# Two pair layers on one core: statistics on two engines and begun sooner, projections by row pairs, one store on another queue, one root straight from the statistics

### Which function is being tuned?

```python
# layer 0, on v = _gn(x)
a = sigmoid((v @ Wa1 + ba1) * (v @ Wa2 + ba2))        # 512x512x16, b likewise with Wb1, Wb2
z = einsum('bikc,bkjc->bijc', a, b)
x = x + sigmoid(v @ Wg + bg) * ((_ln(z) * ln2_g + ln2_b) @ Wz + bz)
# layer 1, on v = _gn(x)
xn = _layernorm(v, ln1_w, ln1_b)                      # over the 128 channels of each point
h = (xn @ pi_w.T + pi_b) * sigmoid(xn @ gi_w.T + gi_b) * mask
# two triangle products of the quarters of h give y (64 channels)
x = x + (yn @ po_w.T + po_b) * sigmoid(yn @ go_w.T + go_b)   # yn = _layernorm(y)
```

### What does the change do?

The small weight loads are issued by two engines in turn, and the first two chunks of `x` for stage 1 behind them, ahead of the preparation's end. In stage 1 ScalarE takes the sum and the sum of squares of 6 of the 32 channel groups, and VectorE the statistics of the other 26; behind the last chunk stage 1 issues the first six loads of stage 2. Stage 2 rounds and subtracts two rows (1024 elements) in one instruction, with three PSUM slots of two rows and one instead of two buffers for the products, six groups to a loop body instead of eight, and a Sigmoid of one column ahead of the loop. Stage 4 issues the stores of `x1` from ScalarE instead of from the queue that loads. In stage 5 ScalarE's root reads the statistics directly, with scale and bias, and the instruction of VectorE that made the variance is gone; a Sigmoid of one column stands ahead of the loop.

```diff
@@ -86,9 +86,15 @@
         with nc.Block() as block:
             @block.sync
             def _(sp):
-                for dst, src in loads:
+                for dst, src in loads[0::2]:
                     sp.dma_start(dst, src).then_inc(loaded, 16)
+                load_ahead(sp)
                 sp.wait_ge(loaded, 16 * len(loads))
+
+            @block.scalar
+            def _(act):
+                for dst, src in loads[1::2]:
+                    act.dma_start(dst, src).then_inc(loaded, 16)
...
-def stage1_statistics(nc, K, x, N):
-
-    T = 128
+def stage1_statistics(nc, K, W, x, N, ahead):
+
+    T, BY_ACT = 128, 6
+    BY_DVE = 32 - BY_ACT
     chunks = N * N // P // T
     x_v = x.rearrange("(p n t) c -> n p t c", p=P, t=T)
     with ExitStack() as stack:
         s = Scope(nc, stack, "s1")
         xt = s.sbuf("xt", [P, 2, T, P])
-        stats = s.sbuf("stats", [P, 32, chunks, 6])
-        mv = s.sbuf("mv", [P, 32, 2])
-        square = s.sbuf("square", [P, 32])
+        loaded = s.sems("loaded", 2)
+
+        def load(sp, r, u):
+            sp.dma_start(xt[:, u, :, :], x_v[bass.ds(r * 2 + u, 1)].rearrange("a p t c -> p (a t) c")).then_inc(loaded[u], 16)
+
+        def load_ahead(sp):
+            for u in range(2):
+                load(sp, 0, u)
+
+        prepare(nc, K, W, load_ahead)
+        stats = s.sbuf("stats", [P, BY_DVE, chunks, 6])
+        unused = s.sbuf("unused", [P, BY_ACT, T * 4], BF16), s.psum("unused_ps", [P, BY_ACT, T * 4])
+        sums, total = s.sbuf("sums", [P, 2, BY_ACT, chunks]), s.sbuf("total", [P, 2, BY_ACT])
+        mv = s.sbuf("mv", [P, BY_DVE, 2])
+        square = s.sbuf("square", [P, BY_DVE])
         wide = s.sbuf("wide", [P, 2, 32, 4])
         moments = s.psum("moments", [P, 2])
-        loaded = s.sems("loaded", 2)
         used, aggregated, wide_ready, moments_ready = s.sem("used"), s.sem("aggregated"), s.sem("wide_ready"), s.sem("moments_ready")
+        summed, reduced = s.sem("summed"), s.sem("reduced")
...
             @block.sync
             def _(sp):
-                with sp.Fori(0, chunks // 2) as r:
+                with sp.Fori(0, chunks // 2 - 1) as r:
                     for u in range(2):
                         sp.wait_ge(used, r * 2 + (u + 1))
-                        sp.dma_start(xt[:, u, :, :], x_v[bass.ds(r * 2 + u, 1)].rearrange("a p t c -> p (a t) c")).then_inc(loaded[u], 16)
+                        sp.wait_ge(summed, r * 2 + (u + 1))
+                        load(sp, r + 1, u)
+                for k in range(ahead.GROUPS):
+                    ahead.load(sp, 0, k)
 
             @block.vector
             def _(dve):
-                dve.sem_inc(used, 2)
                 with dve.Fori(0, chunks // 2) as r:
                     for u in range(2):
                         dve.wait_ge(loaded[u], r * 16 + 16)
-                        for g in range(32):
+                        for g in range(BY_DVE):
                             last = dve.bn_stats(stats[:, g, bass.ds(r * 2 + u, 1), :].rearrange("p a s -> p (a s)"),
                                                 xt[:, u, :, 4 * g:4 * g + 4])
                         last.then_inc(used, 1)
...
+                dve.wait_ge(summed, chunks)
+                dve.tensor_reduce(total[:], sums[:], AX.X, ALU.add).then_inc(reduced, 1)
...
+                def chunk(r, u):
+                    act.wait_ge(loaded[u], r * 16 + 16)
+                    if not isinstance(r, int) or r or u:
+                        act.wait_ge(summed, r * 2 + u)
+                    for g in range(BY_ACT):
+                        for m, func in enumerate((ACT.Identity, ACT.Square)):
+                            last = act.activation(unused[m][:, g, :].rearrange("p (t c) -> p t c", c=4),
+                                                  xt[:, u, :, 4 * (BY_DVE + g):4 * (BY_DVE + g) + 4], func,
+                                                  accum_out=sums[:, m, g, bass.ds(r * 2 + u, 1)])
+                    last.then_inc(summed, 1)
+
+                for u in range(2):
+                    chunk(0, u)
+                with act.Fori(1, chunks // 2) as r:
+                    for u in range(2):
+                        chunk(r, u)
...
+def gates_input(nc, stack, x, N):
+
+    s = Scope(nc, stack, "s2in")
+    e = Input()
+    e.U, e.GROUPS = 4, 6
+    CB = N // P
     x_v = x.rearrange("(i p q) c -> p i q c", q=CB, p=P)
+    e.xt = s.sbuf("xt", [P, e.GROUPS, e.U, CB, P])
+    e.loaded = s.sems("loaded", e.GROUPS)
+
+    def load(sp, r, k):
+        sp.dma_start(e.xt[:, k, :, :, :], x_v[:, bass.ds((r * e.GROUPS + k) * e.U, e.U)]).then_inc(e.loaded[k], 16)
+
+    e.load = load
+    return e
...
-        high, low = s.sbuf("high", [P, 4, U, N], FP16), s.sbuf("low", [P, 4, U, N], FP16)
+        high, low = s.sbuf("high", [P, GROUPS, U, N], FP16), s.sbuf("low", [P, GROUPS, U, N], FP16)
         first, gate = s.sbuf("first", [P, 2, N]), s.sbuf("gate", [P, 2, N])
-        ab = s.sbuf("ab", [P, 2, 4, N])
-        bias = s.sbuf("bias", [P, 2])
-        x_ps = s.psum("x_ps", [P, U, BANK])
-        p_ps = s.psum("p_ps", [P, 2, 2, BANK])
-        loaded, stored = s.sems("loaded", GROUPS), s.sems("stored", 2)
+        ab = s.sbuf("ab", [P, 2, 3, N])
+        bias, bias_gate = s.sbuf("bias", [P, 2]), s.sbuf("bias_gate", [P, 1])
+        x_ps = s.psum("x_ps", [P, SLOTS, 2, BANK])
+        p_ps = s.psum("p_ps", [P, 2, BANK])
...
+                pe.sem_inc(done, 2 * GROUPS)
+
+                def turn(r, g, h):
+
+                    k, n = g % GROUPS, (2 * g + h) % SLOTS
+                    if h == 0:
+                        pe.wait_ge(loaded[k], (r + g // GROUPS) * 16 + 16)
+                    pe.wait_ge(rest_ready, r * PAIRS + (2 * g + h + 1))
+                    for j in range(2):
+                        for q in range(CB):
+                            last = pe.transpose(x_ps[:, n, j, q * P:(q + 1) * P], xt[:, k, 2 * h + j, q, :], K.ident[:])
                     last.then_inc(turned, 1)
 
                 def product(r, g, m):
-                    pe.wait_ge(rest_ready, r * BODY + (U * g + U + U))
-                    pe.wait_ge(gated, r * GROUPS + (g + 1))
+                    pe.wait_ge(rest_ready, r * PAIRS + (2 * g + 2 + SLOTS))
+                    if m == 0:
+                        pe.wait_ge(opened, r * GROUPS + (g + 1))
+                    else:
+                        pe.wait_ge(gated, r * GROUPS + (g + 2))
                     half = slice(32 * m, 32 * m + 32)
                     for weights, part, start, stop in ((K.Wab_high, high, True, False), (K.Wab_low, high, False, False),
                                                        (K.Wab_high, low, False, True)):
                         for j in range(U):
-                            last = pe.matmul(p_ps[32 * j:32 * j + 32, g % 2, m, 0:N], weights[:, half], part[:, g % 4, j, :],
+                            last = pe.matmul(p_ps[32 * j:32 * j + 32, m, 0:N], weights[:, half], part[:, g % GROUPS, j, :],
                                              start=start, stop=stop)
                     last.then_inc(done, 1)
 
...
+                def step(r, g, end=None):
+                    for h in range(2):
+                        if end is None or g + 2 < end:
+                            turn(r, g + 2, h)
+                        if end is None or g + 1 < end:
+                            product(r, g + 1, h)
...
+                act.sem_inc(opened, 1)
+
+                def round_high(r, g, h):
+                    act.wait_ge(turned, r * PAIRS + (2 * g + h + 1))
+                    if h == 0:
+                        act.wait_ge(done, r * PAIRS + (2 * g + 2))
+                    act.activation(high[:, g % GROUPS, 2 * h:2 * h + 2, :], x_ps[:, (2 * g + h) % SLOTS, :, 0:N], ACT.Copy,
+                                   scale=K.gn_scale[:]).then_inc(rounded, 1)
 
                 def open_first(r, g):
-                    act.wait_ge(done, r * (2 * GROUPS) + (2 * g + 1 + 8))
+                    act.wait_ge(done, r * PAIRS + (2 * g + 1 + 2 * GROUPS))
                     act.wait_ge(gated, r * GROUPS + (g + 1))
-                    act.activation(first[:, g % 2, :], p_ps[:, g % 2, 0, 0:N], ACT.Identity, bias=bias[:, 0:1]).then_inc(opened, 1)
+                    act.activation(first[:, g % 2, :], p_ps[:, 0, 0:N], ACT.Identity, bias=bias[:, 0:1]).then_inc(opened, 1)
...
+                def step(r, g, end=None):
                     sigmoid(r, g)
+                    if end is None or g + 3 < end:
+                        round_high(r, g + 3, 0)
+                    if end is None or g + 2 < end:
+                        open_first(r, g + 2)
+                    if end is None or g + 3 < end:
+                        round_high(r, g + 3, 1)
 
                 for g in range(2):
-                    for j in range(U):
-                        round_high(0, g, j)
+                    for h in range(2):
+                        round_high(0, g, h)
```

(141 more changed lines are left out.)

62 lines of the change are left out of this document (31 added, 31 removed).

### What does the profiler show before the change?

The page is one execution under the profiler, slowest core; times in us unless marked ns, Lnnn a source line. Parts: engine busy times, 40 slices in busy tenths (PEclk is TensorE's granted clock), DMA queues, the critical chain, the costliest instruction groups (busy, mean ns, idle before and its releaser), DMA issues. The chain is left out here.

```text
span 4945.9 us, 90448 instructions
## 1 busy us (share of the span) xinstructions
PE 4032.7 (82%) x26438; PEld 2225.3 (45%) x26438; DVE 4055.3 (82%) x5836; ACT 3362.1 (68%) x4752; POOL 2672.1 (54%) x1428
## 2 busy tenths in 40 slices
PE   0004898794699999969999999979999987888888
PEld 0002555452355555535555555545554433444444
DVE  4888888778788887779999999967779997777777
ACT  0004999754577777658888888856667776888887
POOL 0000000085577777747777777763324426888887
PEclk9999999997799999979999999999999998999999
DMA  7996889653999999969998898876668859999999
GB/s 273 369 382 255 319 321 331 238 175 118 297 360 367 361 355 347 340 227 310 314 313 307 313 314 311 311 248 227 229 229 296 303 207 346 407 404 403 403 403 365
DMA packets 700450, 1532.72 MB, mean 310 GB/s; under 512 B 32800, under 2 KB 50656, under 8 KB 697952
## 3 DMA queue, kind: packets, MB, share of 16 engines
q1 hardware_dynamic: 632800, 1397.68, 79.9%
q10 hardware_dynamic: 67584, 134.23, 7.0%
HBM read 1009.59 MB, written 522.19 MB: 310 GB/s over the span
## 5 line engine op out<-in xcount | busy, mean ns | idle before, releaser
L1654 POOL TENSOR_TENSOR s_oT<-s_gated,s_x1t 128x1024 f32<-128x1024 f32 x256 | 689.2, 2697 | 222.9 <-DVE s_gated L1573 217.9
L888 POOL TENSOR_TENSOR s_x1T<-s_gz,s_xT 128x512 f32<-128x512 f32 x512 | 651.5, 1273 | 204.1 <-DVE s_gz L854 202.2
L1029 POOL TENSOR_TENSOR s_low<-s_xc,s_high 128x1024 f16<-128x1024 f32 x256 | 547.6, 2139 | 257.2 <-ACT s_high L992 257.1
L1331 PE MATMUL s_y_ps<-s_ab 128*128 128x512 f16 x3072 | 678.4, 379 | 1.8 <-DVE s_ab L1402 1.8
L795 PE MATMUL s_g_ps<-s_xT,s_Wg 128*128 128x512 f32 x1024 | 523.8, 593 | 0.0
L854 DVE SCALAR_TENSOR_TENSOR s_gz<-s_z_ps,k_z_bias,s_g 128x512 f32<-128x512 f32 x512 | 384.5, 751 | 164.3 <-ACT s_g L821 162.1
L634 POOL MEMSET s_total<- 128x2048 f32 x1 | 1.8, 1809 | 956.4 <-POOLq L41 956.4
L821 ACT ACTIVATE s_g<-s_g_ps,s_bg 128x512 f32<-128x512 f32 x512 | 352.0, 687 | 191.4 <-PE s_g_ps L795 191.4
L1573 DVE SCALAR_TENSOR_TENSOR s_gated<-s_p_ps,k_po_bias,s_gate 128x1024 f32<-128x1024 f32 x256 | 328.7, 1284 | 178.8 <-ACT s_gate L1610 156.0
L1331 PEld LDWEIGHTS s_y_ps<-s_ab 128*128 128x128 f16 x3072 | 300.5, 98 | 343.4 <-issue 2.1
L468 DVE SCALAR_TENSOR_TENSOR s_low<-s_x_ps,k_gn_scale,s_high 128x512 f16<-128x512 f32 x512 | 359.8, 744 | 89.0 <-ACT s_high L425 88.4
(11 more groups left out here) (216 smaller groups left out, 9458.2 us busy)
## 6 DMA issues: line engine op xcount, KB each, us to landing
s_xt<-in_x SPq DMA_DIRECT2D x128, 1024.0 KB, 6.9
s_xt<-in_x SPq DMA_DIRECT2D x256, 512.0 KB
x_d<-s_x1T SPq DMA_DIRECT2D x128, 1024.0 KB, 8.7
s_xt<-x_d SPq DMA_DIRECT2D x128, 1024.0 KB, 9.3
h_d<-s_h SPq DMA_DIRECT2D x128, 1024.0 KB, 6.5
s_x1t<-x_d SPq DMA_DIRECT2D x128, 1024.0 KB, 14.1
out<-s_ot ACTq DMA_DIRECT2D x128, 1024.0 KB, 9.3
s_mask_b<-mask_d SPq DMA_DIRECT2D x128, 512.0 KB, 4.4
```

The source lines that it names most:

```text
L888: pool.tensor_tensor(x1T[:, i // U, i % U, :], gz[:, i % 4, :], xT[:, i % 8, :], ALU.add).then_inc(added, 1)
L1029: pool.tensor_tensor(low[:, n % 4, :, :], xc[:, n % 4, :, :], high[:, n % 4, :, :], ALU.subtract).then_inc(rest_ready, 1)
L1331: last = pe.matmul(y_ps[:, ib, 0:N], ab[:, u % 2, 0, a, kb, ib * P:(ib + 1) * P], ab[:, u % 2, 1, b, kb, :], start=m == 0, stop=m == len(t ...
L1654: pool.tensor_tensor(oT[:, n % 4, :, :], gated[:, n % 4, :, :], x1t[:, n // 2, 2 * (n % 2):2 * (n % 2) + 2, :], ALU.add).then_inc(added, 1)
```

### How long did it take before?

| | before |
|---|---|
| time, median of 3 runs | 4955.36 us (4944.73 to 4981.35) |
| profiled execution | 4947.65 us, span 4945.9 us |
| busy share: PE, DVE, ACT, POOL | 82%, 82%, 68%, 54% |
| DMA | 1532.72 MB, 310 GB/s |
| stage 1, first load issued / first statistics | 37.59 us / 62.68 us |
| stage 1, scale of the normalization ready | 430.15 us |
| stage 2, first load issued / first transpose | 431.45 us / 437.16 us |
| stage 2, table loads of ScalarE, 450 to 940 us | 29 of 1283 ns |
| stage 5, L1075 on VectorE | 32 of 1523 ns, 48.7 us |
| stage 5, table loads of ScalarE | 46 at L997, 31 at L982, 1283 ns each |

### Did it help?

The edit saved 2.6% of the run time.

The kernel after takes 4837.49 us (median of 4 runs, 4836.23 to 4838.8) against 4967.28 us for the kernel before (4 runs, 4944.73 to 4981.35): ratio 0.9743, 95% interval 0.97 to 0.9786. It is 2.6% faster. The kernel before spread over 37 us, and its profiled execution is near the fast end: the two medians differ by 129.8 us, the two profiled spans by 111.4, and no trace places the 18 us between.

The account below looks back on a forecast made before the run. Prediction: stage 1 bound by reads of x, stage 2 by ScalarE, stage 4 by full DMA engines. Savings of 45, 40, 24 (stage 5: 20 and 4) and 6 us, together 115 us, took 4955 to 4840 us, range 4795 to 4885 us.

Parts of the forecast that it names:

- Stage 1, 45 us forecast: Stage 1 and preparation: bound by reads of x; reads starting 25 us sooner, faster reads and a shorter tail save 45 us.
- a buffer freed sooner: Stage 1: with 26 instead of 32 statistics, buffers come free before their successors land; reads at 385 to 390 GB/s, about 10 us.
- The loads for stage 2 issued ahead: End of stage 1: stage 2's first transpose came 5.6 us behind its own load, which would now be there.
- The feared ScalarE activations of over 2 us each: Stage 1, slower side: 12 strided activations per chunk make a chunk 26 instead of 21.7 us; over 1% slower had chance 0.01.
- Stage 2, 40 us shorter forecast: Stage 2: bound by ScalarE; wider roundings and 29 fewer table loads give 3.7 us per group, saving 40 us over 128 groups.
- The single product buffer: Stage 2, slower side: it stalls TensorE every group and eats the gain; part of the 5010 us case, over 1% slower 0.01.
- Stage 4, 6 us forecast: Stage 4: DMA engines full, TensorE busy 94%; loads no longer stand behind a store, saving 6 us.
- the bandwidth stays: Stage 4: DMA engines are full (1.04) at 353 GB/s, so bandwidth stays and the gain is only 6 us.
- Stage 5, 24 us forecast: Stage 5: 20 us from table loads gone in 15 loop bodies, and 4 us from the removed variance instruction.
- The table load at the start of each loop body: Stage 5: the body's first gate waits for it, VectorE idling 1.41 us; gone in 15 bodies, 20 us.
- the removed variance instruction: Stage 5: it lies beside ScalarE's table load for the root, so most of its 48.7 us turn into a wait; 4 us gained.

### Why the total was right and two of its terms were not

The measured outcome, 2.6% faster (4837.5 against 4967.3 us), has two main causes and one counterweight. Stage 4 became 76 us shorter because the stores of `x1` left the queue of the loads; with them put back on that queue, behind loads that don't wait for the sums, stage 4 took 855.8 us instead of 796. Stage 1 and the preparation became 54 to 63 us shorter, because the reads of `x` began 25 us sooner and ScalarE took over 6 of the 32 groups; with one group on ScalarE the stage ended 29 us or more later. Stage 5 gave 18 us (11 to 19 over the kernels with this stage). Stage 2 gave 43 back, because its instructions became two rows wide; with rows again and all else kept it took 492.4 us instead of 585.1, and the kernel 4752.0 us. That the forecast of 4840 us met the time was luck: it was 83 us too hopeful in stage 2, 70 us too low in stage 4 and 18 us too low in stage 1, and these errors cancelled.

- **Stage 1, 45 us forecast, 63 measured (54 to 63 over the kernels with this stage).** The reads started 25 us sooner, as forecast: the first statistic came at 37.2 instead of 62.7 us. That a buffer freed sooner keeps the reads going was right too; mis-sized was the pace, taken as 385 to 390 GB/s and measured as 405 to 415 over these kernels (100 to 300 us). The forecast's own figures would have given more, too: 134 MB at 385 to 390 instead of 370 GB/s are 14 to 19 us, not 10. A chunk took 20.2 us instead of 22.1 (from first statistic to the start of the last chunk, over 15), 28 us in all. With one group on ScalarE instead of six, the reads fell to 369 GB/s and stage 2's first transpose came at 412.6 us, so the sharing is worth some 30 us and the early start 25. The loads for stage 2 issued ahead gave 4 us where 5.6 were counted. The feared ScalarE activations of over 2 us each took 0.6 us.
- **Stage 2, 40 us shorter forecast, 43 longer measured: the step that failed.** It said that ScalarE bounds the stage, that two wide roundings cost it less than four narrow ones, and that TensorE's own work then allows 3.7 us per group. The cost of a wide rounding was right (1114 ns), and the 29 table loads went. The saving was mis-sized: four roundings were counted as 4 x 686 ns, but they overlap, and 512 of them were busy for 323.7 us, so they cost 2.53 us per group and the wide ones 2.23 (285.0 us), 0.30 us less and not 0.52. The 3.5 us given as ScalarE's bound also left the table loads in. Neither decided the outcome; what did is that adding up an engine's work gives a lower bound, not the time. TensorE takes turns and products in the program's order, and the second turn of a group stands behind a product that needs the subtraction of the turn before. From start to start the loop holds the product (0.76 us), the turn (1.13), the rounding (1.15) and the subtraction (1.34): 4.38 us per group. A wide instruction costs less than two narrow ones, but the next engine can't start on the first row until both are done, so the loop grew from 3.80 to 4.38 us while ScalarE's sum fell. (Table loads between the groups had made the mean before 4.04 us.) The profile before held the clue: from product to product a group took 3.80 us, with ScalarE next to full and TensorE waiting 0.16 us for the subtraction, so the loop was already as long as ScalarE's work. With TensorE's order changed alone the stage took 531.8 us, since a second loop through ScalarE's order (4.02 us) took its place.
- **The single product buffer,** named as the way to the slower side, was not the brake: with both products back to back the stage was shorter, and with rows and the single buffer it ran with TensorE busy 298.5 of 300 us.
- **Stage 4, 6 us forecast, 76 measured: the second step that failed.** It read a DMA share of 1.04 at 353 GB/s as "the bandwidth stays". The share was 1.05 at 391 GB/s as well, so it showed occupied engines and not a reached limit. With stores on their own queue TensorE's transposes lost all of their waiting for `x` (47.4 us before; the 6.5 us after are for VectorE), and TensorE, busy 680 of 680 us, now sets the pace. The issue order was not it: with two queues and loads held back until the sums are done the stage took 795.6 us. The Trainium skill, page "DMA: Bandwidth & Descriptors", section "Issuing engines are not separate DMA queues", says that starting DMAs from several engines saves only the sequencer's time to start them, which is usually small beside the DMA. The saving was not small here: 361 GB/s from one queue and 391 from two, with no load waiting for a sum in either, and 60 us of the stage; there the measurement decides. Whether it is the sequencer's time and nothing else isn't settled: with one queue and no waiting for sums the sync engine issued for about 350 of 400 us, but in the kernel before it waited for sums in 149.6 of 400 us, and stage 4 took 872 us.
- **Stage 5, 24 us forecast, 18 measured.** The table load at the start of each loop body went, as forecast, and carried most of it; without the one-column Sigmoid the stage took 1054.0 us, against 1038.9 in the kernel after and up to 1045.9 in others with this stage. That the removed variance instruction (48.7 us busy) would mostly turn into a wait was right: the reciprocal behind it waited 37.5 us instead of 0.8. What it gave in time, forecast as 4 us, is not resolved: 1056.5 against 1054.0 us is within the spread of equal stages. The Trainium skill, page "ScalarE: Activation LUTs", section "What ACT_TABLE_LOAD costs", gives about 1283 ns for the load and about 1380 ns for a drain. The trace agrees with the first; the second isn't seen here: in the kernel before, the load began at 2604.40 us, 0.02 us after the activation before it, the gate at 2605.69, and VectorE lost 1.41 us.

### What carries over to other kernels?

Before merging instructions, follow one item around the engines: if its turn, rounding, subtraction and product, in the order in which each engine takes them, add up to the measured period, then the period is a loop of latencies, and wider instructions make it longer even while an engine's sum falls. A busy share of the DMA engines is no proof that the bandwidth is reached; where loads and stores share a queue, move one of them to the queue of an engine with idle time and look at the GB/s. Where two functions alternate in a loop on ScalarE, call the one whose table is loaded at the body's end once ahead of the loop.

### What did the runs show of the hardware that was not expected?

- Loads and stores together moved 353 to 361 GB/s from one queue and 390 to 391 GB/s from two, at the same DMA share of 1.04 to 1.05. A load of `z` landed after 8.5 and 9.4 us (medians) in the two kernels with one queue, and after 5.3 us in the kernel after and 7.2 us in the one with two queues and late loads. What makes the difference, inside the queues or in the sync engine's time to issue, is not shown.
- Reads of 8.4 MB chunks through two buffers ran at 415 GB/s (405 to 410 in five kernels with the same stage 1) when VectorE held each buffer for 15.5 us, at 369 with 18.5 us and at 380 with 19.1 us. Between one chunk and the next VectorE waited an even 4.1 to 5.3 us in the first case, and an uneven 0.6 to 6.4 us in the others.
